# x1 held in SBUF, all shared tiles ahead of the routed ones, and routed results added in DRAM by accumulating scatters

**Trace summary.** One profiled execution on the slowest core, in us unless ns is written; L12 is line 12 of the kernel. 1 busy time (PEld: TensorE's weight loads), 2 busy tenths in 40 slices (PEclk: granted clock), 3 DMA queues, 4 the chain that ended last, 5 costly groups with the idle time before them and its releaser, 6 DMA issues.

```text
span 920.0 us, 22647 instructions
## 1 busy us (share of the span) xinstructions
PE 835.0 (91%) x6468; PEld 680.1 (74%) x6469; DVE 488.8 (53%) x1403; ACT 411.1 (45%) x935; POOL 349.7 (38%) x647
## 2 busy tenths in 40 slices
PE   3999999999998789788899999999999999999930
PEld 3677777777776477667778888888888888888820
DVE  4778788787788477445333223232332323232787
ACT  3555565656556434333233333333333333333554
POOL 5555555545554006677712232323223232322000
PEclk9999999999999799889999999999999999999975
DMA  3545222222310147776621111111111111112896
GB/s 115 202 188 200 69 62 81 79 68 63 91 46 30 59 137 229 224 249 213 200 64 51 47 57 46 57 46 52 51 48 55 46 55 48 52 51 72 283 307 229
DMA packets 72011, 99.42 MB, mean 108 GB/s; under 512 B 8240, under 2 KB 62896, under 8 KB 70832
## 3 DMA queue, kind: packets, MB, share of 16 engines
q1 hardware_dynamic: 49568, 59.16, 20.7%
q10 hardware_dynamic: 15888, 22.03, 7.4%
q0 software_dynamic: 6528, 17.90, 5.3%
HBM read 59.07 MB, written 39.99 MB: 108 GB/s over the span
## 4 chain that ended last, share of the span: by engine, by line
PE 43%; DMA 3%; DVE 2%; ACT 1%; issue 1%; POOL 0%; SPq 0%; ACTq 0%; POOLq 0%
PE psum L738 23%; PE psum L821 14%; PE psum L804 4%; DMA got_sb<-routed_y 2%; PE psum L720 2%; DVE own_sb L1546 1%; ACT out_sb L1129 1%; DVE f_stats L1552 0%; POOL slot_rows L563 0%; DMA in_sb<-slot_rows 0%; DMA slot_rows<-send_sb,index_sb 0%; DMA sum_rows<-y_sb 0%; DVE hT_lo L1303 0%; ACT hT_hi L1078 0%; SPq L423 0%
## 5 line engine op out<-in xcount | busy, mean ns | idle before, releaser
L1309 DVE TENSOR_TENSOR h_sb<-psum,h_sb 128x512 f32<-128x512 f32 x104 | 71.7, 690 | 270.9 <-PE psum L738 266.6
L545 POOL TENSOR_TENSOR turn<-ones 128x1 f32<-128x1 f32 x160 | 31.5, 197 | 276.7 <-ACT y_sb L1087 254.2
L821 PE MATMUL psum<-down_sb,hT_sb 128*128 x576 | 136.2, 379 | 0.0
L821 PEld LDWEIGHTS psum<-down_sb,hT_sb 128*128 128x128 f32 x576 | 103.8, 190 | 11.1
L978 ACT ACTIVATE h_sb<-psum 128x512 f32<-128x512 f32 x104 | 62.2, 598 | 108.3 <-PE psum L738 81.0
L972 ACT ACTIVATE in_hi<-psum 128x256 fp32r<-128x256 f32 x104 | 39.9, 383 | 106.6 <-PE psum L720 105.2
L1222 DVE TENSOR_TENSOR scores<-psum,causal 128x1024 f32<-128x1024 f32 x64 | 77.9, 1219 | 10.8 <-PE psum L641 10.8
L563 POOL DMA_INDIRECT slot_rows<-send_sb,index_sb x64 | 70.7, 1105 | 22.0 <-issue 21.0
L587 POOL DMA_INDIRECT routed_y<-y_sb,back_index x72 | 72.9, 1013 | 12.1 <-issue 1.4
L915 ACT ACTIVATE kerT<-psum,gb_sb 128x128 f32<-128x128 f32 x128 | 48.2, 457 | 52.3 <-PE psum L628 52.3
L1087 ACT ACTIVATE y_sb<-psum 128x256 f32<-128x256 f32 x72 | 27.6, 384 | 93.6 <-PE psum L821 93.6
(11 more groups left out here) (182 smaller groups left out, 1979.0 us busy)
## 6 DMA issues: line engine op xcount, KB each, us to landing
slot_rows<-zero_rows SPq DMA_DIRECT2D x8, 1161.0 KB, 5.0
in_sb<-slot_rows SPq DMA_DIRECT2D x72, 129.0 KB, 2.0
got_sb<-routed_y SPq DMA_DIRECT2D x16, 512.0 KB, 7.5
xT_sb<-xT SPq DMA_DIRECT2D x32, 128.0 KB, 3.3
x_sb<-x SPq DMA_DIRECT2D x32, 128.0 KB, 2.1
x_rows<-x_sb ACTq DMA_DIRECT2D x32, 128.0 KB, 1.7
down_sb<-ffn_w SPq DMA_DIRECT2D x8, 512.0 KB, 3.9
in_sb<-x_rows SPq DMA_DIRECT2D x32, 128.0 KB, 3.4
```

The source lines that it names most:

```text
L545: pool.tensor_tensor(turn[:, column:column + 1], ones[:, 0:1], ones[:, 0:1], ALU.mult).then_inc(done, 1)
L821: mm = pe.matmul(y_ps, h_part[:, m, :], w, start=m == 0 and n == 0, stop=m == inner - 1 and n == len(parts) - 1)
L1309: dve.tensor_tensor(h_sb[:, :], up_ps, h_sb[:, :], ALU.mult).then_inc(h_done, 1)
```

**Timings so far.**

- median of 3 runs: 920.75 us
- the profiled execution's own time: 921.88 us
- its span in the profile: 920.0 us
- TensorE busy (PE): 835.0 us, 91%
- VectorE busy (DVE): 488.8 us, 53%
- ScalarE busy (ACT): 411.1 us, 45%
- GpSimd busy (POOL): 349.7 us, 38%
- DMA: 99.42 MB, 108 GB/s over the span
- shares of the chain that ended last: TensorE 43%, DMA 3%, VectorE 2%

**Computes.**

```python
x1 = layernorm(x + attention(x))
shared = (silu(x1 @ sg_w.T) * (x1 @ su_w.T)) @ sd_w.T
probs = sigmoid(x1 @ router_w.T + routing_bias)
topk_p, topk_idx = top_k(probs, 2)
topk_p = topk_p / sum(topk_p)
w[token, topk_idx] = topk_p
g = einsum('th,eih->tei', x1, wg)
u = einsum('th,eih->tei', x1, wu)
y = einsum('tei,ehi->teh', silu(g) * u, wd)
routed = einsum('te,teh->th', w, y)
out = layernorm(x1 + shared + routed)
```

**Patch.** x1 stays in SBUF (27 tiles in a part of the place of the up weights, 5 in a tile of their own); the shared expert, the residual and the scatter into `slot_rows` read it there, and `x1_rows` is gone. The last up weights are loaded when the x1 tiles on their place are used up. All 32 shared tiles run before the 72 slot tiles. A row in `slot_rows` carries five words: two positions, two weights and the row in `sum_rows`. VectorE picks a slot's weight from them, ScalarE multiplies by it when it copies the result, and GpSimd scatters the result into `sum_rows` with an accumulating DMA, each after the landing of the one before. Unused slots point to spare rows. At the end the eight quads are loaded from `sum_rows` alone, after the last scatter, normalised in place and stored. TensorE's steps of the attention stage and the shared steps of all engines are written out instead of looped.

```diff
-    early = tiles // 2 + EARLY_MORE
+    early = tiles
+    RESIDENT = tiles - LATE_X1
...
+        def x1_row(t):
+
+            if not isinstance(t.index, int):
+                return x1_all[:, bass.ds(t.index, 1), :].rearrange("p n c -> p (n c)")
+            if t.index < RESIDENT:
+                return x1_all[:, t.index, :]
+            return x1_late[:, t.index - RESIDENT, :]
...
             def load_slots(t):
-                if isinstance(t.index, int):
-                    sp.wait_ge(inT_mm, t.index - 1)
-                wait(sp, back_row_done, t.index - 1 - early)
-                sp.dma_start(in_sb[:, t.parity, :], row_tile(slot_rows, t.index - early)).then_inc(in_loaded[t.parity], 16)
...
+                m = t.index - early
+                wait(sp, inT_mm, t.index - 1)
+                wait(sp, weight_done, m - 1)
+                wait(sp, back_set, m - 1)
+                sp.dma_start(in_sb[:, t.parity, :], row_tile(slot_rows, m)).then_inc(in_loaded[t.parity], 16)
...
-                sp.dma_start(own_sb[:, b, :, :], row_tiles(sum_rows, q, 4)).then_inc(own_loaded[b], 16)
-                for k in range(TOP_K):
-                    results = routed_y[FIRST_RESULT + k * tiles * P:FIRST_RESULT + (k + 1) * tiles * P, :]
-                    sp.dma_start(got_sb[:, b, k, :, :], row_tiles(results, q, 4)).then_inc(own_loaded[b], 16)
...
+            for b in range(2):
+                sp.wait_ge(y_sent[b], slot_tiles // 2 * 16)
+            for q in range(quads):
+                sp.dma_start(own_sb[:, q, :, :], row_tiles(sum_rows[DUMP:, :], q, 4)).then_inc(own_loaded[q], 16)
+            for q in range(quads):
+                sp.wait_ge(out_done, q * 4 + 4)
+                sp.dma_start(row_tiles(out, q, 4), own_sb[:, q, :, :]).then_inc(out_stored, 16)
+            sp.wait_ge(out_stored, 16 * quads)
...
-                pool.wait_ge(send_loaded[b], u.round * 16 + 16)
                 carry(turn_done, i, 0)
-                for j in range(2):
+                for n in (2 * i, 2 * i + 1):
                     for k in range(TOP_K):
                         pool.indirect_dma_start(
-                            out=slot_rows, in_=send_sb[:, b, j, :], in_offset=None,
-                            out_offset=bass.IndirectOffsetOnAxis(ap=index_sb[:, b, k, j:j + 1], axis=0)
+                            out=slot_rows, in_=x1_row(Tile(0, n)), in_offset=None,
+                            out_offset=bass.IndirectOffsetOnAxis(ap=position_i[:, k, n:n + 1], axis=0)
                         ).then_inc(sent[b], 16)
...
+            def number_rows(t):
                 m, b = t.index - early, t.parity
-                pool.wait_ge(back_row_done, m + 1)
+                pool.wait_ge(in_loaded[b], (t.round - early // 2) * 16 + 16)
                 wait(pool, y_sent[b], (t.round - early // 2) * 16)
                 carry(back_turn_done, m, 1)
-                pool.tensor_copy(back_index[:, b:b + 1], back_row[:, b:b + 1]).then_inc(back_set, 1)
+                pool.tensor_copy(back_index[:, b:b + 1], in_sb[:, b, C + SUM_ROW:ROW]).then_inc(back_set, 1)
+
+            def send_back(t, after=None):
+                m, b = t.index - early, t.parity
+                wait(pool, y_sent[1 - b], (t.round - early // 2 + b) * 16)
+                if after:
+                    number_rows(after)
                 pool.wait_ge(back_set, m + 1)
                 pool.wait_ge(y_done, t.index + 1)
                 carry(y_turn_done, m, 2)
                 pool.indirect_dma_start(
-                    out=routed_y, in_=y_sb[:, b, :], in_offset=None,
-                    out_offset=bass.IndirectOffsetOnAxis(ap=back_index[:, b:b + 1], axis=0)).then_inc(y_sent[b], 16)
...
+                    out=sum_rows, in_=y_sb[:, b, :], in_offset=None,
+                    out_offset=bass.IndirectOffsetOnAxis(ap=back_index[:, b:b + 1], axis=0),
+                    compute_op=ALU.add).then_inc(y_sent[b], 16)
...
+            def turn_in(t, routed=False):
+                i, b = t.index, t.parity
+                if routed:
+                    pe.wait_ge(in_loaded[b], (t.round - early // 2) * 16 + 16)
+                else:
+                    pe.wait_ge(x1_done, i + 1)
                 wait(pe, in_lo_done, i)
+                row = in_sb[:, b, :] if routed else x1_row(t)
                 for a in range(halves):
-                    mm = pe.transpose(inT_ps[:, a, :], in_sb[:, b, a * P:(a + 1) * P], ident[:, :])
+                    mm = pe.transpose(inT_ps[:, a, :], row[:, a * P:(a + 1) * P], ident[:, :])
                 mm.then_inc(inT_mm, 1)
...
-            for n in range(FIRST):
-                step(steps_at(0, n))
-            with pe.Fori(FIRST // 2, tiles // 2 - 2) as it:
-                step(steps_at(it, 0))
-                step(steps_at(it, 1))
-            for n in range(tiles - FIRST, tiles):
+            for n in range(tiles):
                 step(steps_at(0, n))
...
-            def store_x1(t):
-                i, b = t.index, t.parity
-                act.wait_ge(x1_done, i + 1)
-                act.dma_start(row_tile(x1_rows, i), x1_sb[:, b, :]).then_inc(x1_stored[b], 16)
...
+                if which == UP and e >= E // 2:
+                    gone = min((e - E // 2 + 1) * E, RESIDENT)
+                    act.wait_ge(y_done, gone)
+                    act.wait_ge(turn_done, (gone + 1) // 2 + 2)
+                elif which == UP and e >= E // 4:
+                    act.wait_ge(experts_done, 1)
+                act.dma_start(raw_words(which, e), ffn_w[e, :, which * CHUNK:(which + 1) * CHUNK]).then_inc(chunk_loaded[j % 2], 16)
...
             def copy_y(t):
                 i, b = t.index, t.parity
                 act.wait_ge(y_mm, i + 1)
+                act.wait_ge(weight_done, i - early + 1)
 
                 wait(act, y_sent[b], (t.round - early // 2) * 16)
                 if isinstance(t.index, int):
                     act.wait_ge(y_stored[b], early // 2 * 16)
-                act.activation(y_sb[:, b, :], y_ps, ACT.Copy).then_inc(y_done, 1)
...
+                act.activation(y_sb[:, b, :], y_ps, ACT.Copy, scale=slot_weight[:, b:b + 1]).then_inc(y_done, 1)
...
-                dve.tensor_tensor(y_sb[:, b, :], y_ps, add_sb[:, b, :], ALU.add).then_inc(y_done, 1)
...
+                wait(dve, y_stored[b], t.round * 16)
+                dve.tensor_tensor(y_sb[:, b, :], y_ps, x1_row(t)[:, 0:C], ALU.add).then_inc(y_done, 1)
...
-            def mix(q, half):
...
+            for q in range(quads):
+                quad_stats(q)
+                quad_moments(q)
+                if q:
+                    quad_scales(q - 1)
```

More of the change, by code:

```diff
@@ L39, in post_ln_block @@
 def post_ln_block(nc, xT, x, wqkv, bqkv, gb_cols, gk_row, bk_row, wo, bo, router, router_bias, ffn_w,
-                  out, x1_rows, sum_rows, slot_rows, routed_y):
+                  out, sum_rows, slot_rows):
     tiles, _, C = x.shape
@@ L61, in post_ln_block @@
     VB = 3 * VH
-    ROW = C + 2
-    FIRST_RESULT = slot_tiles * P + 1
-    AHEAD = 4
+    WORDS = 5
+    FIRST_POS, SECOND_POS, FIRST_WEIGHT, SECOND_WEIGHT, SUM_ROW = range(WORDS)
+    ROW = C + WORDS
+    ZERO_TILES = 9
+    DUMP = ZERO_TILES * P
     with ExitStack() as ctx:
@@ L194, in post_ln_block @@
             ln_shift = at("ln_shift", [1])
-            x1_sb = at("x1_sb", [2, C])
             x1T_sb = at("x1T_sb", [halves, P])
         with ExitStack() as place:
-            sb("weights_place", [3 * E * CHUNK + tiles * P], stack=place)
-            routing = sb("routing", [E * CHUNK - tiles * P], stack=place)
-        assert tiles * P <= 4 * CHUNK
+            sb("gates_and_first_ups", [2 * E * CHUNK + 4 * CHUNK], stack=place)
+            routing = sb("routing", [4 * CHUNK], stack=place)
+            x1_all = sb("x1_all", [RESIDENT, ROW], stack=place)
+        with ExitStack() as place:
+            sb("all_but_last", [4 * E * CHUNK - 6 * C * halves], stack=place)
+            wqkv_sb = sb("wqkv_sb", [halves, 3 * C], stack=place)
+            bqkv_sb = sb("bqkv_sb", [3 * C], stack=place)
+        assert RESIDENT * ROW <= 8 * CHUNK
         used = [0]
@@ L287, in post_ln_block @@
         assert (tiles - FIRST) % 2 == 0 and tiles > 2 * FIRST
-        GOT = 16 * (1 + TOP_K)
-        TABLES = 3
+        TABLES = 1
         SENT = 16 * 2 * TOP_K
+        CHUNKS = [(GATE, e) for e in range(E)] + [(UP, e) for e in range(E)]
+        chunk_step = [2 + j for j in range(E + 4)] + [16, 19, 27, 30]
+        chunk_at = {step: j for j, step in enumerate(chunk_step)}
+        load_at = {step - 2: j for j, step in enumerate(chunk_step) if j > 1}
         def v_view(ap):
@@ L373, in load_add @@
[L373 to L396, removed]
@@ L403, in _ @@
             for b in range(2):
                 sp.wait_ge(sent[b], SENT * (pairs // 2))
-            for n in range(early, early + 2):
+            for n in range(early, routed_end):
                 load_slots(Tile(0, n))
[L407 to L419, removed]
```

(177 more changed lines are left out.)

237 lines of the change are left out of this document (82 added, 155 removed).

**Outcome.** New time over old: 0.9848, so faster.

| | before | after |
|---|---|---|
| median | 921.94 us (4 runs) | 907.81 us (4 runs, 905.78 to 910.59) |
| ratio after / before | | 0.9848, 95% interval 0.9814 to 0.9882 |
| span of the profiled execution | 920.0 us | 905.5 us |

The kernel became 1.5% faster. The page of the kernel after: busy time of TensorE and GpSimd, the granted clock in 40 slices, and the DMA traffic.

A forecast was written before the change was run, and what follows sets the result against it. TensorE was taken to bound the kernel wherever the change acts, except at the shared stage's start and after its last matmul. 920.75 - 10.3 (x1 waits) - 4 (clock) - 3 (late shared tiles) gave about 904 us, range 892 to 935.

The forecast's parts named there:

- term for x1 rows and the clock: First shared tiles: TensorE's 10.3 us of waits for x1 rows go, and 4 us come back from a higher granted clock.
- waits that were forecast to stay: First shared tiles: TensorE's waits on VectorE, 3.8 and 3.7 us, come from splitting and routing work that stays.
- term for the shared tiles that ran last and now run early: Late shared tiles, sharing their time with the last mixing, lose some 3 us on TensorE; running early saves that.
- nothing is won there: Steady routed stage: scatters start 5.2 us apart, TensorE's own pace; its matmuls stay as they are, so no gain.
- the way to a slower kernel: Routed stage: serial accumulating scatters take 6.3 against 5.2 us, 1.1 us in each of 72 tiles, about 980 us; slower: 0.24.
- The time after the last matmul: End of kernel: 23 us of traffic, the scatter 1.0 + 2.4 us, some 9 us filling and draining; about 35 us, as now.

**Why the total fell into the range while most of its terms were off.**

The forecast was 904 us against 920.75, 17 us less; measured were 907.8 against 921.9, 14 us less. The direction and the size of the sum hold, but that the sum came so near is luck. By the spans, gains that were too small in the forecast or not in it were 20.4 us (11.2 in the first 24 shared tiles, 2.2 in the late ones, 7.0 in the attention stage), and losses that it put at nothing were 23.2 us (19.6 in the slot stage, 3.6 after the last matmul); the two nearly cancel.

**The main cause** is the shared stage: 32 tiles took 192.3 us before and 161.6 us after, 30.7 us less. Before, the sync engine's queue asked in order for the x1 rows of TensorE, of the dispatch (GpSimd's scatters of x1 rows into `slot_rows`) and of VectorE; it stood 71.3 us at the dispatch rows for one of two buffers, and TensorE's and VectorE's loads stood behind. The dispatch waited for its rows in turn, so TensorE went in step with it, 6.2 us a tile over the first 24. With x1 in SBUF all three loads are gone and such a tile takes 5.1 us. That the coupling cost most of the time, and not the way through DRAM, is shown: with four dispatch buffers in the kernel before, and x1 still going through DRAM, the first 23 tiles took 124.0 instead of 142.5 us. In the changed kernel they took 118.1 us, so 5.9 of the 24.4 us are left for the way through DRAM and for the waits at the dispatch rows that remained. The forecast priced only TensorE's own waits for rows and the clock, not the pace of the queue.

**The order of the work keeps that gain.** With the four buffers the tile ahead of the slot tiles took 17.1 us, 10.8 of them a wait for slot rows, as the dispatch was not done; the kernel gained 9 us only. In the changed kernel the last dispatch scatter starts at 431.9 us and the first slot tile's activation comes at 473.5, so the 8 more shared tiles ahead more than cover it. More shared tiles ahead do not help by themselves: with 28 instead of 24 of them in the kernel before and nothing else changed, the kernel took 931.9 us (before 923.4), as less work was left beside the mixing of the results at the end.

**The term for x1 rows and the clock was right in kind and too small.** The forecast took the 10.3 us that TensorE waits for x1 rows, and 4 us of clock. In the first 24 shared tiles TensorE's idle time fell from 148.4 - 126.8 = 21.6 to 122.9 - 117.0 = 5.9 us, 15.6 us less, as waits that were forecast to stay went too, the largest of them TensorE's 3.7 us for VectorE's low part of the hidden rows (`hT_lo`). VectorE had stood still for its own x1 rows, 16.8 us; with the four buffers this wait was gone and TensorE's wait for the low part 1.1 us. TensorE's busy time for the same 705 matmuls fell from 126.8 to 117.0 us, 9.9 us, where 4 were taken: the mean granted clock of the stretch rose from 0.93 to 0.97, and from 380 to 430 us from 0.86 to 1.00, once the gaps were closed. By the two means, as an estimate, the clock makes 126.8 x (1 - 0.93 / 0.97) = 5.2 of the 9.9 us, near the 4 of the forecast; where the rest comes from no run shows. The stretch before:

```profile
318.87:467.25 148.38, 126.82 (x705) 107.42 (x706) 81.30 (x152) 55.39 (x91) 79.22 (x114) 0.93 0.64 204
```

and after:

```profile
311.84:434.75 122.91, 116.97 (x705) 102.44 (x706) 78.45 (x147) 54.02 (x90) 74.37 (x82) 0.97 0.48 155
```

The columns are the stretch, its length, the busy time of TensorE, its weight loads, VectorE, ScalarE and GpSimd with instructions, the granted clock, the DMA share and GB/s. The forecast's term for the shared tiles that ran last and now run early, 3 us, was 5.2 us.

**The step "nothing is won there" for the slot stage failed: 19.6 us were lost there.** It held that the pace of the 72 slot tiles is that of TensorE's own matmuls, which the change leaves alone. A step went from 5.20 to 5.46 us (from one tile's activation to the next). The forecast saw that the accumulating scatters follow one another and named their landing as the way to a slower kernel, but as a direct limit: 4.8 us of landing, 1.1 us a tile, 980 us. The landing measured 3.8 us and the scatters still fit into a tile. What it did was indirect: GpSimd read the numbers of the next slot tile only after that landing, the sync engine loaded the next slot tile only after that, and the tile landed 0.4 to 0.9 us ahead of its use, where it had landed 0.9 to 1.2 us ahead. With four columns instead of two for these numbers, read ahead of the wait, the scatters stayed as slow and as serial, a tile took 5.205 us, and the kernel 888.5 us, 19 us less than the change. Overwriting instead of adding, which lands after 2.4 us, gave 886.6 us in one run. So the late load is shown. The trace also shows where the time goes. In every second step the kernel reads an expert's number from SBUF between the turning (TensorE's transposes) of the next slot tile and the matmuls behind it. From 520 to 800 us these are the steps whose load lands about 0.45 us ahead, and there the matmuls follow the turning by 0.4 to 1.0 us; in the others the load lands some 0.9 us ahead and they follow by 0.22 us. This is 9.7 of the some 13 us that the stretch lost. In the kernel before, the same read stands at the same place and costs nothing visible, with the load 0.9 us ahead or more. That the read is what costs the time, as TensorE's sequencer has no lead there, is still argued: no run moved it.

Two scatters can hit the same row, as each token has two routed results. That such scatters must follow one another is stated by the Trainium skill, in "DMA: Bandwidth & Descriptors", section "Rules for kernel authors": an accumulating DMA reads its destination and writes it later, another write of the same bytes that lands in between is lost, and one waits for the earlier DMA's semaphore. No run here tried it without the wait; that the landing is 1.4 us later than that of an overwriting scatter agrees with a read ahead of the write.

**The attention stage was not in the forecast and gave 7.0 us.** ScalarE issued the store of each x1 tile, which had to wait for its own result; the spreading of the inverses of the attention's denominators, for which TensorE waits, stood behind it. With the store alone put back into the changed kernel the stage took 318.0 instead of 311.8 us and the kernel 915.8 instead of 907.8 us; TensorE's waits for the inverses rose from 0.7 to 4.5 us. So the store is shown as the cause of 6.2 of the 7.0 us; whether its traffic has a share beside ScalarE's wait is not.

**The time after the last matmul was forecast as unchanged, about 35 us, and grew to 38.** It was sized by traffic, 8.4 MB at 364 GB/s. In the chain of work that ended last ScalarE has the largest share of this stretch instead, 38%, and the DMAs 19%. ScalarE's activations near the end of the changed kernel:

```profile
883.18 0.28 ACT L1065 ACTIVATE f_std<-f_moments,eps_ln 128x4 f32<-128x4 f32 x1
883.90 2.07 ACT L1072 ACTIVATE own_sb<-own_sb,f_shift,f_inv 128x256 f32<-128x256 f32 x4 [0.44 <-DVE f_shift L1477]
885.88 0.28 ACT L1065 ACTIVATE f_std<-f_moments,eps_ln 128x4 f32<-128x4 f32 x1
886.61 2.07 ACT L1072 ACTIVATE own_sb<-own_sb,f_shift,f_inv 128x256 f32<-128x256 f32 x4 [0.44 <-DVE f_shift L1477]
```

A quad (four tiles of 128 rows) takes 886.61 - 883.90 = 2.71 us: four activations, a square root and a trip to VectorE and back. Eight quads are 21.7 us of the 38, after a scatter that lands at 873.3 us, a first load that lands 3.8 us later and some 4 us until ScalarE starts on that quad. From the last matmul on the DMA engines moved 228 GB/s and were busy 0.69 of the time, so they were not the limit throughout; no run changed this stage.

**What to carry to other kernels.**

Look at the waits of a DMA queue itself: where one in-order queue carries loads for several engines, a wait for one buffer holds them all, and removing the coupling can be worth more than the waits that the busiest engine shows. When a result becomes serial (an accumulate that must wait for the last one), follow everything that stands behind that wait in the same program; here moving one small read ahead of it, into columns of its own, gave 19 us. A store issued by a computing engine is not free when that engine must first wait for its own result.

**What the runs showed of the hardware that was not expected.**

An accumulating indirect scatter of 128 rows of 1 KB took 1.58 us of GpSimd's time and landed 3.8 us after its start; an overwriting one took 1.01 and 2.4 us. With one scatter each 5.2 us, one after another, the accumulating ones were hidden: a step took 5.205 us, before 5.20.
